# The order of two waits ahead of the product pass and the weighted values of an attention layer

**Profile.** The page is one execution under the profiler, slowest core; times in us unless marked ns, Lnnn a source line. Parts: engine busy times, 40 slices in busy tenths (PEclk is TensorE's granted clock), DMA queues, the critical chain, the costliest instruction groups (busy, mean ns, idle before and its releaser), DMA issues.

```text
span 331.9 us, 6251 instructions; the slowest of 8 cores (323.5 to 331.9 us)
## 1 busy us (share of the span) xinstructions
PE 315.9 (95%) x2035; PEld 207.6 (63%) x2035; DVE 272.1 (82%) x516; ACT 255.6 (77%) x397; POOL 175.5 (53%) x395
## 2 busy tenths in 40 slices
PE   6998869999999999999999999999999999999895
PEld 6877847657666576757575766666566564554572
DVE  3659965598998989889889989899998996656953
ACT  1246876679889989888887989999999896651682
POOL 5467645255883677347665656835534545551400
PEclk9999995699999999999999999999999999999999
DMA  7675794014009234540420544047022040000013
GB/s 196 177 218 130 206 211 102 0 36 110 18 11 211 50 81 100 125 97 2 98 62 1 137 119 100 3 109 183 24 65 49 3 104 10 17 1 14 1 49 142
DMA packets 14434, 27.99 MB, mean 84 GB/s; under 512 B 4418, under 2 KB 9186, under 8 KB 14402
## 3 DMA queue, kind: packets, MB, share of 16 engines
q1 hardware_dynamic: 13346, 26.16, 32.2%
q10 hardware_dynamic: 1056, 1.43, 1.6%
HBM read 5.44 MB, written 1.57 MB: 21 GB/s over the span
## 4 chain that ended last, share of the span: by engine, by line
PE 68%; DVE 13%; issue 6%; ACT 6%; DMA 3%; SPq 2%; POOL 1%; DVEq 0%; ACTq 0%; POOLq 0%
PE ps L1037 12%; PE ps L1086 12%; PE ps L1056 12%; PE ps L1018 11%; DVE neg_s L1332 7%; PE ps L962 5%; PE ps L970 3%; DVE attn L1346 3%; PE ps L905 2%; ACT neg_s L827 2%; PE ps L1154 2%; PE ps L1166 2%; ACT attn L816 2%; DMA y<-x 2%; PE ps L997 1%
## 5 line engine op out<-in xcount | busy, mean ns | idle before, releaser
L1346 DVE CUSTOM_DVE_ANT_0 attn<-ps,attn 128x1024 f32<-128x1024 f32 x96 | 117.1, 1220 | 32.8 <-PE ps L1056 30.8
L827 ACT ACTIVATE neg_s<-neg_s,neg_max 128x1024 f32<-128x1024 f32 x96 | 110.6, 1152 | 23.6 <-DVE neg_s L1332 20.8
L1332 DVE TENSOR_SCALAR_CACHE_REDUCE neg_s<-ps 128x1024 f32<-128x1024 f32 x96 | 116.2, 1215 | 1.8 <-PE ps L1018 1.7
L816 ACT ACTIVATE attn<-ps 128x1024 f32<-128x1024 f32 x96 | 97.6, 1017 | 14.0 <-PE ps L1037 13.5
L640 POOL TENSOR_TENSOR crec<-csum,minus_one 128x1 f32<-128x1 f32 x95 | 52.1, 548 | 70.7 <-DVE csum L1346 70.7
L1056 PE MATMUL ps<-gb_st,ga_st 96*128 96x512 f32 x192 | 72.5, 459 | 0.3 <-DVE csum L1346 0.3
L1018 PE MATMUL ps<-k_st,q_st 96*128 96x512 f32 x192 | 66.4, 430 | 2.7 <-DVE neg_s L1332 2.3
L1037 PE MATMUL ps<-q_st,k_st 98*128 98x512 f32 x192 | 64.5, 417 | 4.0 <-DMA q_st<-lse_lo 2.1
L1086 PE MATMUL ps<-attn,vc 128*32 128x256 f32 x768 | 52.7, 390 | 0.2 <-POOL vc L649 0.2
L1037 PEld LDWEIGHTS ps<-q_st,k_st 98*128 98x128 f32 x192 | 34.4, 193 | 21.5 <-ACT attn L816 9.8
L1018 PEld LDWEIGHTS ps<-k_st,q_st 96*128 96x128 f32 x192 | 32.4, 194 | 23.2 <-DVE neg_s L1332 18.7
(11 more groups left out here) (134 smaller groups left out, 338.0 us busy)
## 6 DMA issues: line engine op xcount, KB each, us to landing
ga_st<-g_hi SPq DMA_DIRECT2D x24, 128.0 KB, 2.3
gb_st<-g_hi SPq DMA_DIRECT2D x24, 128.0 KB, 2.3
k_st<-k_hi SPq DMA_DIRECT2D x23, 128.0 KB, 2.3
q_st<-q_hi SPq DMA_DIRECT2D x22, 128.0 KB, 2.3
k_st<-k_lo SPq DMA_DIRECT2D x12, 128.0 KB, 2.4
ga_st<-g_lo SPq DMA_DIRECT2D x12, 128.0 KB, 2.3
gb_st<-g_lo SPq DMA_DIRECT2D x12, 128.0 KB, 2.3
attn_t<-o_s SPq DMA_DIRECT2D x47, 32.0 KB, 1.9
```

The source lines that it names most:

```text
L816: act.activation(attn[:, j % RING, :], wide(st_bank(j)), ACT.Exp).then_inc(st_exp, 1)
L827: act.activation(neg_s[:, s % COPIES, :], neg_s[:, s % COPIES, :], ACT.Exp, bias=neg_max[:, s:s + 1], scale=-1.0, accum_out=row_sum[:, s:s ...
L1332: dve.tensor_scalar(neg_s[:, s % COPIES, :], wide(s_bank(s)), -1.0, 3.4e38, ALU.mult, ALU.min, accum_out=neg_max[:, s:s + 1]).then_inc(s_m ...
L1346: dve.tensor_tensor_reduce(a, wide(gg_bank(j)), a, 1.0, 1e-8, ALU.mult, ALU.add, csum[:, j:j + 1]).then_inc(a_ok, 1)
```

**Timings so far.**

| | before |
|---|---|
| time, median of 3 runs | 329.43 us (328.99 to 329.67) |
| profiled execution, span of its slowest core | 331.9 us (cores: 323.5 to 331.9) |
| TensorE matmuls, busy | 315.9 us, 95% |
| VectorE, busy | 272.1 us, 82% |
| ScalarE, busy | 255.6 us, 77% |
| GpSimd, busy | 175.5 us, 53% |

**Computes.**

```python
# layer norm of x, then attention with 12 heads of 32, n = 1024 tokens
attn = softmax(einsum('bhnd,bhmd->bhnm', q, k) * scale, axis=-1)
gw = softmax(einsum('bhnd,hmd->bhnm', q, gp) / t, axis=-1)      # 20 groups
group_weight = einsum('bhnm,bhkm->bhnk', gw, gw)
attn = attn * group_weight                                      # the product pass
attn = attn / (attn.sum(axis=2, keepdims=True) + 1e-08)         # sum over the queries
out = einsum('bhnm,bhmd->bhnd', attn, v)
x = x + out @ W_proj
# ... then a feed-forward layer with GELU, added to x
```

**Change tried.** Two waits stand ahead of the product on VectorE, and two ahead of the weighted values on GpSimd (with one more at the first tile of a group of heads). The change writes them in the other order. Nothing else is changed.

```diff
@@ GpSimd
                     pool.wait_ge(a_ok, j + 1)
                     pool.tensor_tensor(crec[:, j:j + 1], csum[:, j:j + 1], minus_one[:, :], ALU.pow).then_inc(c_ok, 1)
+                    pool.wait_ge(c_ok, j + 1)
                     if j % NT == 0:
                         for part in range(NC):
                             wait_taken(pool, "v", g, part)
                     if j >= VALUES:
 
                         pool.wait_ge(av_mm, j - VALUES + 1)
-                    pool.wait_ge(c_ok, j + 1)
                     first = m * P + h * HEAD_DIM
                     pool.tensor_tensor(vc[:, j % VALUES, :], v_s[:, g % 2, first:first + HEAD_DIM],
                                        crec[:, j:j + 1].broadcast_to([P, HEAD_DIM]), ALU.mult).then_inc(vc_ok, 1)
@@ VectorE
                     a = attn[:, j % RING, :]
+                    dve.wait_ge(gg_mm, j + 1)
                     dve.wait_ge(st_exp, j + 1)
-                    dve.wait_ge(gg_mm, j + 1)
                     dve.tensor_tensor_reduce(a, wide(gg_bank(j)), a, 1.0, 1e-8, ALU.mult, ALU.add,
                                              csum[:, j:j + 1]).then_inc(a_ok, 1)
```

**After the run.** The kernel now needs 1.0% less time.

The changed kernel took 326.49 us (median; before 329.43 us), a ratio of 0.990 with a 95% interval of 0.9867 to 0.9933: about 1% faster. Where one core had a lower granted clock (core 3 of before's profiled execution, 0.979 and 331.9 us; core 1 of the run with GpSimd's half alone, 0.979 and 331.6 us, whose median therefore has no ratio), cores at a clock of 1.0 are compared instead: these took 323.5 to 326.0 us before and 320.6 to 320.9 us after.

A forecast was written before the change was run, and what follows sets the result against it. The prediction took TensorE to bound the kernel where the change acts; seven steps of 0.05 us less 0.2 us won back gave +0.15 us on the path, so no change was forecast: 329.6 us, range 328.8 to 331.0 us.

The forecast's parts named there:

- five matmul lines with 10 to 12% each: TensorE's chain of waits: said to bound the kernel, with the product's own line holding only 3%, about 10 us.
- a wait with another wait behind it costs an extra step if it is met last: VectorE's product: group-weight wait, now written first, was to lose up to 2.6 us; exponential wait to win back 0.2 us.
- 0.05 us was allowed, with 0.15 us as a bound: Extra step per late-met wait: a third of the 0.15 us release ahead of the product, the whole release as bound.
- seven places on the chain: Products holding TensorE, some six to eight, mostly in the last thirteen tiles: 7 x 0.05 - 0.2 = +0.15 us.
- has idle time there: VectorE ahead of the product: its loss of up to 2.6 us was set against idle time, holding TensorE only on the chain.
- The way to a slower end in the forecast: Product and row maxima behind it: delays reaching TensorE at the bound step, 15 x 0.15 = 2.2 us, hence 331.6 us.
- held for only 0.2 us: GpSimd's weighted values: a further 0.05 us each was to delay little the matmuls behind them, held 0.2 us all run.

**Why the prediction was wrong.**

The forecast was no change, 329.6 us (328.8 to 331.0 us); 326.49 us was measured. The main cause first. The wait for the group-weight matmuls, which ends VectorE's idle time ahead of the product some 50 times in 96 tiles, stood as a separate wait instruction ahead of the product before the change, and rides on the product itself after it. The product then starts 0.04 instead of 0.15 us behind those matmuls, and since product, row maximum, scores and group weights form a loop, TensorE gets 0.11 us back in each turn: where the loop turns once in two tiles, from tile 30 to tile 44, two tiles take 5.43 instead of 5.54 us, and the whole product pass is 3.5 us shorter (239.6 instead of 243.1 us on cores at full granted clock). With the exchange on VectorE alone the kernel took 326.65 us, against 326.49 us with both and 329.43 us before; that is what shows it.

**What bounds the kernel where the change acts.** The forecast said TensorE, from a chain of waits that it read as five matmul lines with 10 to 12% each and 3% for the product; the row has four such lines, with 11 to 12%, and the next has 5%. This was half right. TensorE is busy nearly throughout, but the weight loads of the scores waited 53 times, 18.7 us, for VectorE's row maximum; the 18.7 us stood in the page before; and 43 times, 14.4 us, are left after the change. The chain puts such a step down to TensorE: in the trace of before it runs through the score matmuls from 154.30 us, whose weight load was held until 154.26 us; the pair shows as 0.73 us of matmul, where the pair before it, with its loads done early, took 0.63 us. Its shares are no proof of slack on another engine: with the same instructions in the changed kernel it gave TensorE 39% instead of 68%, and GpSimd 24%, although GpSimd's half of the change alone moved nothing.

**Which wait pays.** The forecast had the mechanism, with the sign turned round. It said that "a wait with another wait behind it costs an extra step if it is met last", and so charged the step to the wait that the change writes first. The mechanism held, the place did not: in the kernel as built the wait written first is part of the working instruction, and the one written behind it is the separate instruction ahead of it. The trace of before shows this on the waits' lines: 96 wait instructions of 21 ns on the line of the second wait, none on that of the first. The Trainium skill says the like, in Perfetto Trace Analysis, section Identifying Dependency Chains: instructions that wait on several engines may have EventSemaphore instructions inserted ahead of them with the additional conditions. By that, one of two waits may stand alone; the trace agrees, with these 96 instructions, and it also tells which of the two.

**How much a step is.** 0.05 us was allowed, with 0.15 us as a bound; 0.11 us was measured, 0.15 less 0.04 us, and the same amount in the other direction where ScalarE's exponential comes last (0.04 before, 0.14 us after).

**How often it counts.** This was the term that was furthest off: seven places on the chain were counted, mostly in the last thirteen tiles, and 3.5 us over 0.11 us are 32. (Of the eight products that fill 0.85 us or more of the chain, three lie in the last thirteen tiles; five come earlier, at 91.5 and from 176.8 to 185.5 us.) That VectorE "has idle time there" was true and beside the point: the idle time lies ahead of the product, waiting for matmuls that TensorE reaches only after the scores, which in turn wait for the row maximum behind the product; so a later start is handed round the loop and not absorbed. With the late wait put ahead of two further wait instructions instead of behind them, the release grew from 0.13 to 0.34 us and the kernel took 338.9 instead of 330.6 us. The way to a slower end in the forecast had this loop in it, with 15 turns, a step of 0.15 us and the other sign.

**GpSimd.** That its half would hardly matter was right. The reason given was that the matmuls with the weighted values were held for only 0.2 us; their weight loads were held 3.3 us more, in ten places, which the forecast left out. The sign of the step was again turned round: the step from reciprocal to weighted values became 0.06 us shorter, not 0.05 us longer. With this half alone the six cores at a granted clock of 0.999 or 1.0 took 323.5 to 324.9 us, against 323.5 to 326.0 us before and 320.6 to 322.1 us with both halves.

The product pass became 3.5 us shorter and the median fell by 2.9 us. The 32 turns are worked out from these 3.5 us; what was read apart from them is the 0.11 us in each pair of tiles from tile 30 to tile 44.

**What to carry to other kernels.**

Where an instruction waits for two things, find in the trace which wait has an instruction of its own on the queue, and write the one that is met last so that it does not: here that was worth 1%. With more than two waits look again, as the order may not be that of the source: when six waits stood ahead of the product, five were built into three instructions, and the late one, written as the first of the five, came last. Before calling an engine's idle time slack, ask whether what it waits for depends in turn on what it does next; a release of 0.1 us inside such a loop counts at every turn. And look at what held the weight loads, not only at matmul lines in the chain.

**What the runs showed of the hardware that was not expected.**

A separate wait instruction is listed with 21 or 50 ns, but the next one starts 0.1 us behind it once it has been met late; two more behind the late one, instead of ahead of it, made the release 0.34 instead of 0.13 us. Met early, while the engine is busy with 1,220 ns of other work, they cost nothing that can be seen; behind a short instruction they do. With four more long-met waits added to the changed kernel, the product that follows the 0.28 us subtraction of a head's log sums started 0.03 us behind its listed end:

```profile
145.64 0.28 DVE L1322 TENSOR_TENSOR lse_lo<-ps,lse_hi 8x128 fp32r<-8x128 f32 x1
145.95 1.23 DVE L1350 CUSTOM_DVE_ANT_0 attn<-ps,attn 128x1024 f32<-128x1024 f32 x1
```

In the changed kernel it started 0.07 us ahead of it, so that the two overlap as listed:

```profile
145.23 0.28 DVE L1322 TENSOR_TENSOR lse_lo<-ps,lse_hi 8x128 fp32r<-8x128 f32 x1
145.44 1.20 DVE L1346 CUSTOM_DVE_ANT_0 attn<-ps,attn 128x1024 f32<-128x1024 f32 x1
```

That pair comes 11 times in the traces, with 0.10 us each: about 1.1 of the 1.2 us by which the product pass was longer with the added waits (240.8 instead of 239.6 us). On GpSimd the same exchange gave 0.06 us instead of 0.11 us. From tile 30 to tile 44 the longer release and the shorter one both counted once in two tiles; why over the whole pass the longer one counted 39 times and the shorter one 32 times was not tried.
